# First chunk of a two-layer kernel: order of the layer 0 work on VectorE and TensorE

### What is the reference?

```
xn    = layernorm(x)
# attention with 4 memory banks; xn is seen as (4, 512, 256), 16 heads of 16
sigma = elu(xn @ Wq.T) + 1
norm  = einsum('bhsd,nhd->nbhs', sigma, memory_norms)        # the normaliser
a     = einsum('bhsd,nhde->nbhse', sigma, memories) / clip(norm, 1e-6)
a     = a * (memory_norms.sum((1, 2)) >= 1e-6)[bank]
out   = einsum('nbhse,hn->bhse', a, softmax(bank_weights)) @ Wo.T
# feed-forward in fp8 (e4m3)
gate, up = fp8(xn) @ fp8(w_gating[0]), fp8(xn) @ fp8(w_gating[1])
ffn   = fp8(gelu_tanh(gate) * up) @ fp8(w_linear)
x     = x + out + ffn
# layer 1: latent attention (16 heads, causal softmax) + mixture of low-rank experts
```

### Which lines change?

For the first chunk alone: VectorE converts the rows and the gate and up weights to fp8 ahead of the exponentials' clips, and forms the bank weights and the selector copy behind them. TensorE's small product for the bank activity moves from ahead of the query product to behind it. The first quarter of gate and up products moves ahead of the normaliser, and the 8 + 5 constant matmuls around the normaliser become 6 + 8 behind the first and the second weight product, in another bank of PSUM. On VectorE the first weight sum moves ahead of the first inner gelu, the second ahead of the weighting as before, and the fp8 copy of `wl` from ahead of the first inner gelu to behind the third weight sum.

```diff
--- before.py
+++ after.py
@@ -842,26 +842,26 @@
                     own(v.tensor_reduce(bsm[:, 2:3], bsm[:, 4:8], AX.X, ALU.add))
                     own(v.reciprocal(bsm[:, 3:4], bsm[:, 2:3]))
                     own(v.tensor_tensor(bsm[:, 9:10], bsm[:, 8:9], bsm[:, 3:4], ALU.mult))
+                    dve.wait_ge(S["xnT_ready"], 1)
+                    v.tensor_copy(xq8, xnT, saturate=True)
+                    dve.wait_ge(ld["wg"], 16)
+                    v.tensor_copy(wg8[:, :, :, :], r_wg, saturate=True).then_inc(S["xq8_ready"], 1)
+                else:
+                    dve.wait_ge(S["xnT_ready"], 2 * n + 1)
+                    v.tensor_copy(xq8, xnT, saturate=True).then_inc(S["xq8_ready"], 1)
+
+                for g in range(KD):
+                    dve.wait_ge(S["e_ready"], KD * n + g + 1)
+                    linked(v.tensor_scalar(ex[:, g], ex[:, g], 1.0, None, ALU.min))
+                    ins = v.scalar_tensor_tensor(sig[:, g], ps[:, 6 + g, :], 1.0, ex[:, g], ALU.add, ALU.max)
+                ins.then_inc(S["sig_ready"], 1)
+                if prev is None:
                     dve.wait_ge(sums_ready, 1)
                     own(v.tensor_scalar(bankw[0:64, :], ps[0:64, 0, 0:1], MEM_EPS, bsm[:, 9:10], ALU.is_ge, ALU.mult))
                     v.tensor_copy(bankw[64:128, :], bankw[0:64, :])
                     dve.wait_ge(ld["const"], 16)
                     for r in range(2):
                         v.tensor_copy(selb[64 * r:64 * r + 64, r, :, :], sel[64 * r:64 * r + 64])
-                else:
-                    dve.wait_ge(S["xnT_ready"], 2 * n + 1)
-                    v.tensor_copy(xq8, xnT, saturate=True).then_inc(S["xq8_ready"], 1)
-
-                for g in range(KD):
-                    dve.wait_ge(S["e_ready"], KD * n + g + 1)
-                    linked(v.tensor_scalar(ex[:, g], ex[:, g], 1.0, None, ALU.min))
-                    ins = v.scalar_tensor_tensor(sig[:, g], ps[:, 6 + g, :], 1.0, ex[:, g], ALU.add, ALU.max)
-                ins.then_inc(S["sig_ready"], 1)
-                if prev is None:
-                    dve.wait_ge(ld["wg"], 16)
-                    v.tensor_copy(wg8[:, :, :, :], r_wg, saturate=True)
-                    dve.wait_ge(S["xnT_ready"], 1)
-                    v.tensor_copy(xq8, xnT, saturate=True).then_inc(S["xq8_ready"], 1)
 
                 def gelu_inner(q):
 
@@ -909,14 +909,15 @@
                 linked(v.tensor_scalar(rhigh, rnorm, bankw[:, :], None, ALU.mult))
                 v.scalar_tensor_tensor(rlow, rnorm, bankw[:, :], rhigh, ALU.mult, ALU.subtract) \
                     .then_inc(S["r_ready"], 1)
+                prep(GU)
+                gelu_inner(0)
+                prep(GU + 1)
+                for j in range(4):
+                    weigh(j)
+                prep(GU + 2)
                 if prev is None:
                     dve.wait_ge(ld["wl"], 16)
                     v.tensor_copy(wl8[:, :, :], r_wl, saturate=True)
-                gelu_inner(0)
-                prep(GU, GU + 1)
-                for j in range(4):
-                    weigh(j)
-                prep(GU + 2)
                 output(0)
                 gelu_inner(1)
                 for j in range(4, 8):
@@ -1300,9 +1301,6 @@
                 if prev is None:
                     pe.wait_ge(ld["ident"], 16)
                     transposes(2 * n)
-                    pe.wait_ge(ld["const"], 16)
-                    pe.wait_ge(prep_dve, 2)
-                    mm(ps[0:64, 0, 0:1], blk[0:64, :], bsm[:, 1:2], start=True, stop=True).then_inc(sums_ready, 1)
                     pe.wait_ge(ld["wq0"], 16)
                 pe.wait_ge(S["xnT_ready"], 2 * n + 1)
                 for g in range(KD):
@@ -1326,18 +1324,22 @@
                     last.then_inc(S["gu_ready"], 1)
 
                 if prev is None:
-                    pe.wait_ge(ld["l0"], 48)
-                    stay_awake(2, 8)
-                    normaliser()
-                    stay_awake(2, 5)
+                    pe.wait_ge(ld["const"], 16)
+                    pe.wait_ge(prep_dve, 2)
+                    mm(ps[0:64, 0, 0:1], blk[0:64, :], bsm[:, 1:2], start=True, stop=True).then_inc(sums_ready, 1)
                 pe.wait_ge(S["xq8_ready"], n + 1)
                 ffn0(0)
-                if prev is not None:
-                    normaliser()
+                if prev is None:
+                    pe.wait_ge(ld["l0"], 48)
+                normaliser()
                 output(0)
                 prep(GU)
+                if prev is None:
+                    stay_awake(7, 6)
                 ffn0(1)
                 prep(GU + 1)
+                if prev is None:
+                    stay_awake(7, 8)
                 output(1)
 
                 def spread(j):
```

More of the change, by code:

```diff
@@ L860, in layer0 @@
                 if prev is None:
-                    dve.wait_ge(ld["wg"], 16)
-                    v.tensor_copy(wg8[:, :, :, :], r_wg, saturate=True)
-                    dve.wait_ge(S["xnT_ready"], 1)
-                    v.tensor_copy(xq8, xnT, saturate=True).then_inc(S["xq8_ready"], 1)
+                    dve.wait_ge(sums_ready, 1)
+                    own(v.tensor_scalar(bankw[0:64, :], ps[0:64, 0, 0:1], MEM_EPS, bsm[:, 9:10], ALU.is_ge, ALU.mult))
+                    v.tensor_copy(bankw[64:128, :], bankw[0:64, :])
+                    dve.wait_ge(ld["const"], 16)
+                    for r in range(2):
+                        v.tensor_copy(selb[64 * r:64 * r + 64, r, :, :], sel[64 * r:64 * r + 64])
                 def gelu_inner(q):
```

### What does the profiler show before the change?

How to read it: one execution, slowest core, us unless ns; L and a number is a source line. 1 busy time by engine, 2 the same in 40 slices (tenths; PEclk the granted TensorE clock), 3 DMA queues, 4 the chain that set the end, 5 groups by cost and what they waited for, 6 DMA issues and landing times.

```text
span 1014.8 us, 24521 instructions
## 1 busy us (share of the span) xinstructions
PE 931.5 (92%) x9005; PEld 605.8 (60%) x9005; DVE 809.3 (80%) x1694; ACT 564.2 (56%) x1114; POOL 247.9 (24%) x312
## 2 busy tenths in 40 slices
PE   4898998998989989999989899899898998999998
PEld 2464545775646556666656654577564655666666
DVE  4778599886775999999967759988677598999993
ACT  1352355776322567777865125577542256778783
POOL 1421034551010322223210103455101032232221
PEclk9899999999999999999999999999999999999999
DMA  9413000000010000000000100000000000000000
GB/s 332 160 38 108 1 1 1 2 0 1 1 42 1 2 1 2 0 0 0 0 1 1 43 1 1 2 1 1 1 1 22 1 1 2 2 0 0 0 1 22
DMA packets 12580, 20.17 MB, mean 20 GB/s; under 512 B 1708, under 2 KB 10908, under 8 KB 12004
## 3 DMA queue, kind: packets, MB, share of 16 engines
q1 hardware_dynamic: 11716, 17.84, 5.1%
q10 hardware_dynamic: 800, 1.45, 0.4%
HBM read 17.19 MB, written 2.10 MB: 19 GB/s over the span
## 4 chain that ended last, share of the span: by engine, by line
PE 67%; DVE 17%; ACT 6%; issue 6%; POOL 2%; DMA 1%; DVEq 0%; ACTq 0%; POOLq 0%
PE ps L1581 5%; PE ps L1583 5%; PE ps L1582 5%; PE ps L1563 5%; PE ps L1244 5%; PE ps L1600 5%; PE ps L1246 4%; PE ps L1245 4%; PE ps L1618 3%; PE ps L1619 3%; PE ps L1617 3%; PE ps L1324 2%; DVE arena L1068 2%; PE ps L1356 2%; PE ps L1310 2%
## 5 line engine op out<-in xcount | busy, mean ns | idle before, releaser
L673 ACT ACTIVATE arena<-ps 128x512 bf16<-128x512 f32 (+1 forms) x352 | 183.1, 520 | 100.0 <-PE ps L1600 78.4
L1105 DVE TENSOR_REDUCE pm<-ps 128x1 f32<-128x512 f32 (+3 forms) x384 | 206.0, 549 | 25.4 <-PE ps L1563 15.8
L1119 DVE TENSOR_TENSOR arena<-ps,arena 128x512 bf16<-128x512 f32 (+1 forms) x352 | 204.3, 589 | 26.0 <-ACT ps L674 24.4
L674 ACT ACTIVATE ps<-ps 128x512 f32<-128x512 f32 (+1 forms) x352 | 182.4, 518 | 0.0
L1617 PE MATMUL ps<-LAT,arena 128*128 128x65 bf16 x1152 | 141.3, 193 | 2.4 <-DVE arena L1119 2.4
L1618 PE MATMUL ps<-LAT,arena 128*128 128x64 bf16 x1152 | 142.0, 195 | 0.0
L1619 PE MATMUL ps<-LAT,arena 128*128 128x65 bf16 x1152 | 140.4, 191 | 0.0
L1581 PE MATMUL ps<-arena,KTH 128*128 (+4 forms) x384 | 125.0, 325 | 0.3
L1582 PE MATMUL ps<-arena,KTH 128*128 (+4 forms) x384 | 125.0, 326 | 0.0
L1563 PE MATMUL ps<-KTH,arena 128*128 128x512 bf16 (+3 forms) x384 | 117.0, 325 | 7.4 <-DVE pm L1105 7.4
L1583 PE MATMUL ps<-arena,KTL 128*128 (+4 forms) x384 | 123.4, 326 | 0.0
(11 more groups left out here) (256 smaller groups left out, 2132.9 us busy)
## 6 DMA issues: line engine op xcount, KB each, us to landing
xg<-x_dram SPq DMA_DIRECT2D x4, 512.0 KB, 3.9
arena<-wg_dram SPq DMA_DIRECT2D x1, 2048.0 KB, 13.1
arena<-wqT_dram SPq DMA_DIRECT2D x1, 2048.0 KB, 10.7
arena<-wo_dram SPq DMA_DIRECT2D x1, 2048.0 KB, 9.3
out_dram<-xg SPq DMA_DIRECT2D x4, 512.0 KB, 3.0
arena<-wgu_dram SPq DMA_DIRECT2D x1, 1376.0 KB, 13.2
const<-const_dram ACTq DMA_DIRECT2D x1, 1088.0 KB, 11.5
arena<-wl_dram SPq DMA_DIRECT2D x1, 1024.0 KB, 16.3
```

Of the source, the lines that this page charges most:

```text
L673: nc.scalar.activation(PH[:, p, cols], s, ACT.Exp)
L674: nc.scalar.activation(s, s, ACT.Exp).then_inc(S["ph_ready"], 1)
L1105: v.tensor_reduce(pm[:, par, at:at + 1], ps[:, bank, 0:w], AX.X, ALU.max, negate=True) \
L1119: v.tensor_tensor(PL[:, p, cols], ps[:, score_bank(c, u), cols], PH[:, p, cols], ALU.subtract) \
```

### How long did it take before?

| | us |
|---|---|
| median of 3 runs | 1022.85 |
| lowest, highest | 1018.85, 1028.88 |
| profiled execution: own time | 1016.82 |
| profiled execution: span | 1014.8 |
| TensorE busy in the span | 931.5 (92%) |
| VectorE busy | 809.3 (80%) |
| ScalarE busy | 564.2 (56%) |
| GpSimd busy | 247.9 (24%) |
| first chunk, 13 to 26 us: TensorE, VectorE busy | 10.65, 6.65 |
| first chunk, 26 to 38.6 us: TensorE, VectorE busy | 8.82, 9.01 |

### What was predicted before the run?

The prediction took a serial chain across TensorE, ScalarE and VectorE in the first 55 us as the bound: 6.2 - 1.4 = 4.8 us gained, perhaps 1 us more. It forecast 1017.8 us, range 1012.5 to 1022.5.

### Did it help?

Run time stayed within half a per cent, down by 0.45%.

| | before | after |
|---|---|---|
| median of 20 runs, us | 1018.76 | 1015.18 |
| lowest, highest, us | 1015.0, 1028.88 | 1012.0, 1019.96 |
| profiled execution: own time, us | 1016.82 | 1012.42 |
| profiled execution: span, us | 1014.8 | 1010.3 |

The ratio after to before is 0.9955, 95% interval 0.9935 to 0.9976: 0.45% faster, about 4.6 us (0.0045 x 1018.76), with 2.4 to 6.6 us inside the interval. The reference itself moved from 1022.85 (3 runs) to 1018.76 us (20 runs), so the ratio says more than the two absolute times.

A forecast was written before the change was run, and what follows sets the result against it.

The forecast's parts named there:

- Main cause: First chunk: row and gate-weight conversions run on VectorE during the query product, so gate products start 6.1 us earlier.
- The constant load: Query product, first chunk: without the small product in front, it starts near 13.6 us, 1.6 us earlier.
- Start of the gate products: TensorE, first chunk: gate products expected at about 20.1 us instead of 26.17, 6.1 us earlier.
- First weighting: VectorE, first chunk: expected at about 32.3 us instead of 38.59, 6.2 us earlier.
- the price of the moved `wl` conversion: VectorE, first chunk: this 1.42 us conversion now delays the second inner gelu, taking 1.4 us off the gain.
- The clock: TensorE, spreading in the first chunk: perhaps 1 us more gain if it keeps its full clock.
- the worst case: Before the spreading and second gate quarter: half-clock constant matmuls plus the `wl` conversion eat the whole lead, giving 1025 us.
- Their price: Constant matmuls on TensorE, first chunk: 0.24 us each, 3.3 us for the 14, mostly in TensorE's gaps.

### Why was the prediction right, and which terms were not?

The prediction added up a gain of 4.8 us (its centre, 1017.8, lies 5.05 under the 1022.85 of before) and the measured ratio, 0.9955 (0.9935 to 0.9976), is one of 4.6 us. The time, 1015.18 us, lies in the stated range of 1012.5 to 1022.5 and 2.6 us under the forecast of 1017.8. That centre was set against the three runs of before (1022.85), whose median over 20 runs is 1018.76.

- **Main cause.** The prediction said that the fp8 conversions of rows and gate weights stood between the query product and the first gate products, and that VectorE could do them while TensorE does the query product. That is what gave the time. With these two conversions alone put back behind the clips, the ratio was 0.9988 (0.996 to 1.0016), layer 1 of the first chunk started 4.4 us later, and 0.7 us of the 5.05 us gain at that point were left. VectorE idled 6.26 us in that kernel, up to 18.14 us, in wait for the exponential, while the rows were at hand from about 14.4 us and the gate weights from about 16.3 (where the two conversions start after the change). The 4.4 us hold more than the conversions: TensorE's idle time in that kernel also cost it the full clock, 0.69 granted and 2.2 us on the gate products and the normaliser.
- **The constant load.** The prediction said that the small product for the bank activity held the query product back, behind a load, by 1.6 us. Counted from the first rows on TensorE, the query product starts 1.5 us earlier. No kernel put this product back alone.
- **Start of the gate products.** Forecast 20.1 us, measured 20.50 (before 26.17).
- **First weighting** (VectorE's first product with the spread reciprocals). Forecast 6.2 us earlier, measured 7.0 (38.59 to 31.59). The prediction kept the 12.4 us between the gate products and it as they were, and left perhaps 1 us open for a full clock in the spreading; 11.1 us were measured. The full clock came: 0.27 us for one of the spreading matmuls instead of 0.42, at a granted clock of 1.00 instead of 0.61. TensorE's wait of 2.94 us for the first weight sum is gone too, as that sum now stands ahead of the first inner gelu. Which of the two gave how much, no kernel separates: none put the weight sum back alone.
- **The step that failed: the price of the moved `wl` conversion, "1.42 us".** The fp8 copy of the second feed-forward weight, moved behind the third weight sum, measured 4.36 us there. GpSimd runs three subtractions in one block from 35.5 to 39.5 us, and VectorE's copy, issued at 35.04, ended at 39.40. With GpSimd made to start them later, the copy took 1.82 us and layer 1 started 2.3 us earlier; with them left out, 1.99 us and 2.4 us earlier, ratio 0.9922 (0.9895 to 0.995). The first explanation of this, that the copy was in the wrong place, fell: moved 7 us ahead it took 1.22 us, a multiplication by a constant in the gelu met the block and took 3.85 instead of 0.43 us, and layer 1 started at the same time.
- **The clock.** In the sum it stood only as an upside, and in the worst case as constant matmuls at half clock. These ran at 1.00, and the fall came elsewhere: because VectorE was held, TensorE idled 1.43 us up to 42.38 us and the four matmuls with the memories behind that took 3.30 us instead of 1.98, at a granted clock of 0.74. With GpSimd's block moved or left out this idle time was gone and they took 1.98 and 1.99 us. That the sum came out so near the truth is in part luck, by two misses that nearly cancel: the lead at the first weighting was 0.8 us larger than forecast, and 1.95 us of it (7.0 less 5.05) were gone by layer 1, where 1.4 had been set aside.
- **What gave nothing measurable.** The normaliser's place behind the gate products, part of the reorder: put back ahead, the first weighting came 2.2 us later, and layer 1 started at 74.38 against 74.31 us, with the same ratio of 0.9955. Likewise the constant matmuls: without all 14 the ratio was 0.9956. The worst case of the prediction, that they eat the lead, did not occur. Their price, 0.24 us each from "eight in 1.90", was read from the row of eight gate products; the constant matmuls have a row of 1.89 us for eight in the kernel before, so it holds: the fourteen took 3.37 us.

The Trainium skill, page "SBUF — State Buffer", section "Who interferes with whom", says that a VectorE instruction in a two-port mode and a GpSimd instruction exclude each other, and that whoever issues first has the pair of ports for the whole instruction. The traces agree that they exclude each other: 4.36 against 1.82 us for the same copy. They differ in who goes first: VectorE's copy has its start at 35.04 us, and yet GpSimd's subtractions from 35.48 and 36.92 us ran through in 1.48 and 1.39 us. The third began at 38.28 and took 1.25 us instead of 0.27, and the copy ended at 39.40. So the copy's own work most likely lies there, behind the second subtraction, and the copy had waited out at least two GpSimd instructions.

Still open is how much of the 2.4 us at layer 1 reaches the end of the kernel when the low parts are kept and spread over free stretches; the kernel in which GpSimd started them later had a ratio of 0.9948 against 0.9955, inside the noise. In its profiled execution, and in that of the kernel without the low parts, the lead was lost again further on, in stretches with a lower granted clock (0.93 and 0.97, against 1.00 after the change); whether that is chance or comes of the lead, these runs do not show.

### What carries over to other kernels?

When an engine idles for an operand while converting work of later stages has its data at hand, do that work there: here this was worth 4.4 of the 5.05 us. Before you price an instruction that moves, look at what GpSimd does at the new time, not the old one; work released by a load stays where it is while the chain moves into it. And price a local lead only up to the next place where TensorE waits: the wait of 1.43 us there was followed by 1.3 us more for the next four matmuls and 0.4 more for the gate products behind them.

### What did the runs show of the hardware?

- A VectorE conversion or multiplication by a constant between SBUF tiles, met by a gapless run of GpSimd subtractions, did not end before GpSimd's second one: 4.36 and 3.87 us for a copy that took 1.22 to 1.99 in the kernels where it missed that run, and 3.85 and 3.84 us for a multiplication of 0.43. The weighting (L903, one input in PSUM) kept 2.46 to 2.48 us for four in the kernel after and all its variants, also beside GpSimd's subtractions (from 31.59 us in the kernel after). With the block beside the outer gelu, four multiplications of two SBUF tiles took 3.86 instead of 2.48 us.
- It goes both ways: beside the `wl` conversion GpSimd's cast of 128x688 took 1.75 us in the kernel before, and 0.76 where VectorE's conversion was not beside it. A GpSimd subtraction of 128x48 took 1.25 us instead of 0.27 when the conversion got its turn.
- Idle time of 4.48 us ahead of the gate products was followed by a granted clock of 0.69 and 3.60 instead of 1.90 us for eight of them. Ahead of the matmuls with the memories of the second half, an idle time of 0.95 us was followed by 1.00, and idle times of 1.43, 1.07 and 2.35 us by 0.74, each in one execution.
